# A mixture-of-experts and linear-attention block on one core: the first piece of tokens sent out earlier, a dense step ahead of the routed ones, and products of zeros on TensorE

## The chip, the cores and the metric

The kernel runs on one core of a Trainium2 chip. The metric is device time in microseconds (us) for one execution. The kernel before took 143.35 us in the median of three runs (142.49 to 145.79).

## The reference, cut to what matters

```python
xn = layernorm(x)                                   # x: 2 x 1024 x 128, so N = 2048 tokens
# attention, 16 heads of 8, linear
z = layernorm(xn) * gamma + beta
q, k, v = split(z @ Wqkv);  q = elu(q) + 1;  k = elu(k) + 1
kv = einsum('bhld,bhle->bhde', k, v)
att = einsum('bhld,bhde->bhle', q, kv) / (einsum('bhld,bhd->bhl', q, k.sum(l)) + 1e-6)
attention = xn + att @ Wout
# mixture of 8 experts, 2 for each token, at most cap = N*2*1.25/8 = 640 tokens for an expert
top_v, top_i = top_k(xn @ Wg.T, 2);  gates = softmax(top_v)
pos  = how many earlier choices, in token order, went to the same expert;  keep = pos < cap
h    = tokens of each expert @ W1;  h = gelu(h[:, :256]) * h[:, 256:];  y = h @ W2
moe  = sum over the two choices of keep * gate * y
out  = x + attention + moe
```

## The kernel before, in words

The 2048 tokens are 16 tiles of 128, in four groups of four; `xs` holds them and becomes the accumulator. VectorE and ScalarE normalise the tiles into `xa`, TensorE transposes them (L948) and makes the expert scores (L956). VectorE chooses two experts for eight tiles at a time (`choose`, L681 to L694), TensorE counts the earlier choices (`earlier_choices`), VectorE turns the counts into slot numbers (`slots`, L707 to L716), and GpSimd scatters each tile twice into a sorted table `x_slots` in HBM (L434), 32 indirect transfers in all. Before that SyncE fills the table with empty rows (L335).

Expert 0 is "dense": it is computed for all tokens and weighted by a gate that may be zero. Two of its four groups are done early, between the choices (`early_product`, `early_results`); two come at the very end. The seven other experts are "routed": when all scatters have landed, SyncE reads the sorted rows back (L351), and each expert is done in two steps, of three and two tiles of 128 slots.

A product of high accuracy is three TensorE products of halves (L935 to L937). A step is `up` (twelve such products into `bank_h`), GELU on ScalarE (L605), the product with the gate half on VectorE (L901), and `down` (L1157) into `bank_y`. ScalarE scales the results into `rows` (L588), and GpSimd scatters them, a tile at a time, to `y_rows` by token and choice, the last expert's to `y_last` (L447): 35 indirect transfers. SyncE fetches both tables (L358, L363), VectorE adds them to `xs` (L788), and SyncE stores the output (L367).

Between the choices and the routed steps lie QKV (16 tiles; L757 adds the bias, L550 takes the exponential, L763 makes the ELU), the sums into the attention state (L1047, four tiles behind QKV), and eight attention rounds of two tiles: numerators (L1088), division (L796 to L800), transposes (L1098), projection (L1105), sum (L807).

The program is written for each engine by hand, one instruction queue for each, with semaphores between them. So the order on an engine is the order in the code: an instruction that waits holds all that stand behind it on its engine.

## Time and profile before

| what | value |
| --- | --- |
| median of three runs | 143.35 us |
| profiled execution | 143.32 us, span 141.6 us |
| busy in the span: PE, DVE, ACT, POOL | 107.1, 93.2, 68.7, 75.1 us |
| mean granted TensorE clock | 0.946 |
| HBM read and written | 10.04 and 11.15 MB |

In the profile PE is TensorE, PEld its loading of weights, DVE is VectorE, ACT ScalarE, POOL GpSimd and SP SyncE; a line such as L447 is a line of the kernel. Issuing transfers does not count as busy time on SP and ACT; on POOL the indirect transfers do show, as the time in which it makes their descriptors. The span runs from the first to the last instruction; the time of an execution also holds what lies around it, 1.72 us here.

### The profile page before, as it was taken

How to read it: one execution, taken by the hardware profiler on the slowest of the kernel's cores; microseconds unless marked ns; L12 is line 12 of the kernel's file. 1: busy time of each engine (PE TensorE's matmuls, PEld its weight loads, DVE VectorE, ACT ScalarE, POOL GpSimd, SP SyncE). 2: the span in 40 equal slices, each digit the busy share in tenths (PEclk: the TensorE clock that was granted, in tenths of full speed). 3: DMA queues.
4: the chain of work that ended last, by engine and by line, in shares of the span. 5: the costliest groups of instructions: out<-in, count | busy, mean ns of one | idle time of the engine just before them, and what ended most of it. 6: DMA issues, size and time to landing. Idle time of an engine off the chain costs nothing.

```text
span 141.6 us, 2294 instructions
## 1 busy us (share of the span) xinstructions
PE 107.1 (76%) x705; PEld 96.3 (68%) x705; DVE 93.2 (66%) x299; ACT 68.7 (49%) x164; POOL 75.1 (53%) x92
## 2 busy tenths in 40 slices
PE   0039999599888884798399999999999988965000
PEld 0029766489777763686299999999999987655000
DVE  0699789945566876997346687897757330463990
ACT  0478785126658751223536566767766644410000
POOL 7700707877787787780000277877877777730000
PEclk9999999869999999999968999999999999999855
DMA  3999999999311111113990011111111111696847
GB/s 97 263 337 285 285 382 319 357 345 298 116 59 61 39 62 41 59 59 83 313 302 18 0 56 37 56 57 41 56 61 57 37 56 56 201 307 184 255 119 218
DMA packets 31980, 21.35 MB, mean 151 GB/s; under 512 B 2224, under 2 KB 29872, under 8 KB 31968
## 3 DMA queue, kind: packets, MB, share of 16 engines
q1 hardware_dynamic: 29104, 16.41, 41.0%
q0 software_dynamic: 2144, 4.53, 9.5%
q10 hardware_dynamic: 720, 0.27, 0.9%
q8 instruction: 6, 0.10, 0.3%
q14 instruction: 6, 0.05, 0.1%
HBM read 10.04 MB, written 11.15 MB: 150 GB/s over the span
## 4 chain that ended last, share of the span: by engine, by line
PE 64%; DVE 21%; issue 7%; DMA 3%; ACT 2%; DVEq 0%
PE bank_y L1157 14%; PE bank_h L935 11%; PE bank_h L937 10%; PE bank_h L936 10%; PE bank_x L1105 3%; PE bank_y L1047 3%; PE bank_x L1118 3%; DMA xs<-in_x 3%; PE bank_x L1016 3%; PE bank_y L956 2%; DVE pre L763 2%; DVE xs L788 2%; DVE stats L632 2%; PE bank_a L1088 2%; PE bank_x L1098 2%
## 5 line engine op out<-in xcount | busy, mean ns | idle before, releaser
L447 POOL DMA_INDIRECT y_rows<-rows,target_i x30 | 30.0, 999 | 25.4 <-ACT rows L588 16.9
L434 POOL DMA_INDIRECT x_slots<-xa,slot_i x32 | 32.7, 1022 | 14.3 <-issue 9.4
L901 DVE TENSOR_TENSOR hid<-gelu,bank_h 128x384 f32<-128x384 f32 (+2 forms) x32 | 16.3, 510 | 19.0 <-ACT gelu L605 18.8
L1157 PE MATMUL bank_y<-w_sb,hid 128*128 128x128 f32 x172 | 21.9, 276 | 2.3 <-issue 2.3
L1157 PEld LDWEIGHTS bank_y<-w_sb,hid 128*128 128x128 f32 x172 | 20.9, 192 | 2.8 <-issue 2.7
L935 PE MATMUL bank_h<-xg_hi,w_lo 128*128 128x384 f32 (+1 forms) x56 | 20.2, 360 | 1.3 <-DVE xg_lo L852 1.2
L605 ACT ACTIVATE gelu<-bank_h 128x384 f32<-128x384 f32 (+2 forms) x32 | 14.6, 457 | 12.0 <-PE bank_h L937 11.0
L936 PE MATMUL bank_h<-xg_lo,w_hi 128*128 128x384 f32 (+1 forms) x56 | 17.9, 320 | 0.0
L937 PE MATMUL bank_h<-xg_hi,w_hi 128*128 128x384 f32 (+1 forms) x56 | 17.9, 320 | 0.0
L588 ACT ACTIVATE rows<-bank_y,gate_slot 128x128 f32<-128x128 f32 x35 | 10.5, 364 | 10.7 <-PE bank_y L1157 10.7
L935 PEld LDWEIGHTS bank_h<-xg_hi,w_lo 128*128 128x128 f32 x56 | 11.0, 197 | 1.9 <-DVE xg_lo L852 1.6
L948 PE MATMUL bank_x<-ident,xa 128*128 128x128 f32 x16 | 4.1, 427 | 9.3 <-ACT xa L470 9.3
L936 PEld LDWEIGHTS bank_h<-xg_lo,w_hi 128*128 128x128 f32 x56 | 11.1, 198 | 0.0
L937 PEld LDWEIGHTS bank_h<-xg_hi,w_hi 128*128 128x128 f32 x56 | 11.0, 197 | 0.0
L757 DVE SCALAR_TENSOR_TENSOR pre<-bank_h,inv,bias 128x256 f32<-128x256 f32 x16 | 7.6, 481 | 5.2 <-PE bank_h L937 4.8
L948 PEld LDWEIGHTS bank_x<-ident,xa 128*128 128x128 f32 x16 | 3.2, 232 | 9.7 <-issue 8.4
L852 DVE TENSOR_TENSOR xg_lo<-bank_x,xg_hi 128x384 fp32r<-128x384 f32 (+1 forms) x14 | 6.8, 487 | 3.2 <-ACT xg_hi L577 3.0
L550 ACT ACTIVATE expo<-pre,minus_one 128x512 f32<-128x512 f32 x8 | 5.8, 722 | 6.2 <-DVE pre L757 6.2
L1047 PE MATMUL bank_y<-val,pre 128*128 128x130 f32 x32 | 6.7, 300 | 2.7 <-DVE pre L763 2.0
L935 PE MATMUL bank_h<-xT_hi,w_lo 128*128 128x512 f32 x16 | 8.3, 518 | 0.5 <-POOL xT_lo L422 0.3
L1047 PEld LDWEIGHTS bank_y<-val,pre 128*128 128x128 f32 x32 | 5.0, 189 | 5.0 <-DVE pre L763 4.0
L567 ACT ACTIVATE attT<-bank_x 128x256 f32<-128x256 f32 x8 | 3.1, 383 | 9.9 <-PE bank_x L1098 9.9
(156 smaller groups left out, 237.8 us busy)
## 6 DMA issues: line engine op xcount, KB each, us to landing
x_slots<-vacant SPq DMA_DIRECT2D x7, 340.0 KB, 6.9
rows<-x_slots SPq DMA_DIRECT2D x7, 340.0 KB, 5.7
w_raw<-in_w SPq DMA_DIRECT2D x4, 512.0 KB, 7.3
y_rows<-zeros SPq DMA_DIRECT2D x2, 1024.0 KB, 12.5
expo<-y_rows SPq DMA_DIRECT2D x8, 256.0 KB, 5.0
xs<-in_x SPq DMA_DIRECT2D x4, 256.0 KB, 4.6
y_last<-zeros SPq DMA_DIRECT2D x1, 1024.0 KB, 11.2
qT<-y_last SPq DMA_DIRECT2D x4, 256.0 KB, 4.0
```

Of the source, the lines that this page charges most:

```text
L434: nc.gpsimd.indirect_dma_start(x_slots, bass.IndirectOffsetOnAxis(ap=slot_i[:, k, t:t + 1], axis=0), xa[:, t, :], None,).then_inc(rows_out ...
L447: nc.gpsimd.indirect_dma_start(y_rows if r < R - 1 else y_last, bass.IndirectOffsetOnAxis(ap=target_i[:, n:n + 1], axis=0), rows[:, n, 0:D ...
L588: ins = nc.scalar.activation(rows[:, n, 0:D], bank_y[:, j * D:(j + 1) * D], ACT.Copy, scale=gate_slot[:, n:n + 1])
L605: nc.scalar.activation(gelu[i % 2][:, 0:cols], bank_h[2 * c][:, 0:cols], ACT.Gelu).then_inc(gelu_ready, 1)
L757: nc.vector.scalar_tensor_tensor(pre[:, t, :], bank_h[t % 4][:, 0:2 * D], inv2[:, t:t + 1], bias[:, 0:2 * D], ALU.mult, ALU.add).then_inc( ...
L901: nc.vector.tensor_tensor(hid[s % 2][:, c, 0:cols], gelu[i % 2][:, 0:cols], bank_h[2 * c + 1][:, 0:cols], ALU.mult).then_inc(hid_ready, 1)
L935: nc.tensor.matmul(dst, a_lo, b_hi, start=True, stop=False)
L936: nc.tensor.matmul(dst, a_hi, b_lo, start=False, stop=False)
L937: return nc.tensor.matmul(dst, a_hi, b_hi, start=False, stop=True)
L948: ins = nc.tensor.transpose(bank_x[g % 2][:, j * P:(j + 1) * P], xn[:, g * GROUP + j, :], ident[:, :])
L1047: ins = nc.tensor.matmul(bank_y[:, b * (D + 2):(b + 1) * (D + 2)], pre[:, t, D:2 * D], val[:, t, :], start=(t % TB == 0), stop=(t % TB == ...
L1157: ins = nc.tensor.matmul(bank_y[:, j * D:(j + 1) * D], hid[s % 2][:, c, j * P:(j + 1) * P], w2_sb[:, e, c, :], start=(c == 0), stop=(c == ...
```

## The change

It changes many places together.

- **First piece.** The choices are made for tiles 0 to 3 and then for tiles 4 to 15, instead of twice eight. A tile's partition now holds four neighbouring tokens, so loads and stores of tokens, of empty slots, of sorted rows and of results are one run in each partition; the counting of earlier choices is rewritten for that order (`earlier`, `same`, `ones_bf`). The second piece's transposes, scores and choice stand ahead of the early dense products.
- **GpSimd.** Its two elementwise subtractions go to VectorE. One more indirect transfer, into a table `spare` that nobody reads, stands ahead of the first real one. In the second row of transfers it waits for each tile's own rows (`y_evac` counts tiles), and the last two experts, not one, go to tables of their own.
- **TensorE.** 15 + 2 + 2 + 4 products of a zero tile (`busy`), which nobody reads, stand around the first transposes and scores. Sums into the attention state lag QKV by six tiles, each batch has its own bank, and the numerators have four banks. One late dense step is done as step 0, before the routed steps; the first routed expert is split into two and three tiles; `down` alternates between two banks.
- **ScalarE and VectorE.** ScalarE makes the second normalisation's root from the first variance, takes over the denominators, and keeps every second projection in `val` for a later sum. VectorE's sums of normalised tokens, kept projections, dense results and fetched results are spread over the steps by `SUMS_IN_STEP`.

```diff
-KV_LAG = 4
+KV_LAG = 6
+QUERIES_AT = {5: 0, 7: 1}
 RESULTS_AT = 2
-HALVES = 2
+CHUNKS = ((0, 4), (4, 16))
+BUSY = (15, 2, 2, 4)
 W1_IN_QKV = {4: 1}
+LOW_X_IN_QKV = {0: 2, 2: 3}
 LOW_IN_QKV = {6: 1}
-W1_IN_STEP = {(0, 0): 2, (1, 0): 3, (3, 0): 4, (5, 0): 5, (7, 0): 6, (9, 0): 7}
-LOW_IN_STEP = {(0, 1): 2, (2, 1): 3, (4, 1): 4, (6, 1): 5, (8, 1): 6, (10, 1): 7}
-SUMS_IN_STEP = {(1, 1): ("first", 0), (2, 1): ("first", 1), (3, 1): ("first", 2), (4, 1): ("first", 3),
-                (5, 1): ("early", 0), (7, 1): ("early", 1)}
+W1_IN_STEP = {(0, 1): 2, (2, 1): 3, (4, 0): 4, (6, 0): 5, (8, 0): 6, (10, 0): 7}
+LOW_IN_STEP = {(1, 1): 2, (3, 1): 3, (5, 1): 4, (7, 1): 5, (9, 1): 6, (11, 1): 7}
+SUMS_IN_STEP = {(1, 1): (("dense", 0),), (2, 1): (("first", 0), ("kept", 1)), (4, 1): (("first", 1), ("kept", 3)), (6, 1): (("first", 2), ("kept", 5)),
+                (8, 1): (("first", 3), ("kept", 7)), (10, 1): (("early", 0),), (12, 1): (("early", 1),),
+                (14, 1): (("choice", 0),), (15, 1): (("choice", 1), ("dense", 15))}
 DROPPED = 16384.0
+FIRST_PARTS = ((0, 2), (2, 3))
 PARTS = ((0, 3), (3, 2))
+LAST = 2
...
-    steps = [(e, j0, nj, r) for r, (e, j0, nj) in enumerate(routed_steps)] + all_token_steps[EARLY:]
+    steps = [all_token_steps[EARLY]] + [(e, j0, nj, r) for r, (e, j0, nj) in enumerate(routed_steps)] \
+        + all_token_steps[EARLY + 1:]
...
+    pe_pieces = [("numerators", 0), ("numerators", 1)]
+    for u in range(U + 2):
+        pe_pieces += ([("numerators", u + 2)] if u + 2 < U else []) \
+            + ([("transposes", u - 1)] if 0 <= u - 1 < U else []) \
+            + ([("projection", u - 2)] if u >= 2 else [])
...
-            pool.wait_ge(w1_hi_ready, 1)
-            nc.gpsimd.tensor_tensor(w1_lo[:, 0, :], w1_raw[:, 0, :], w1_hi[:, 0, :].bitcast(F32),
-                                    ALU.subtract).then_inc(w1_first_ready, 1)
-            pool.wait_ge(xT_hi_ready, 1)
-            nc.gpsimd.tensor_tensor(xT_lo[:, 0:512], xT[:, 0:512], xT_hi[:, 0:512].bitcast(F32),
-                                    ALU.subtract).then_inc(xT_first_ready, 1)
+
+            pool.wait_ge(vacant_ready, 2)
+            nc.gpsimd.indirect_dma_start(spare, bass.IndirectOffsetOnAxis(ap=spare_i[:, 0:1], axis=0),
+                                         vacant[:, 0, 0, :], None).then_inc(spare_stored, 16)
+            pool.wait_ge(spare_stored, 16)
 
 
             pool.wait_ge(vacant_stored, 16 * R)
-            for h in range(HALVES):
-                pool.wait_ge(xn_act_ready, (h + 1) * GH)
+            for h, (t0, t1) in enumerate(CHUNKS):
+                pool.wait_ge(xn_act_ready, t1 // GROUP)
+                pool.wait_ge(slots_ready, h + 1)
+                pool.wait_ge(gates_ready, h + 1)
                 for k in range(TOP_K):
-                    pool.wait_ge(slots_ready, TOP_K * h + k + 1)
-                    if k == 0:
-                        pool.wait_ge(gates_ready, h + 1)
-                    for t in range(h * TH, (h + 1) * TH):
+                    for t in range(t0, t1):
                         nc.gpsimd.indirect_dma_start(
                             x_slots, bass.IndirectOffsetOnAxis(ap=slot_i[:, k, t:t + 1], axis=0), xa[:, t, :], None,
                         ).then_inc(rows_out, 16)
...
-            pool.wait_ge(zeros_stored, 16 * (TOP_K + 1))
+            pool.wait_ge(zeros_stored, 16 * (TOP_K + LAST))
             for r in range(R):
-                if 2 <= r < R - 1:
+                last = r - (R - LAST)
+                if 2 <= r and last < 0:
                     pool.wait_ge(y_stored[r % 2], 16 * ST * (r // 2))
                 pool.wait_ge(target_ready, r + 1)
-                for i, (j0, nj) in enumerate(PARTS):
-                    pool.wait_ge(y_evac, len(PARTS) * r + i + 1)
-                    for n in range(r * ST + j0, r * ST + j0 + nj):
-                        nc.gpsimd.indirect_dma_start(
-                            y_rows if r < R - 1 else y_last,
-                            bass.IndirectOffsetOnAxis(ap=target_i[:, n:n + 1], axis=0), rows[:, n, 0:D], None,
-                        ).then_inc(y_stored[r % 2] if r < R - 1 else y_last_stored, 16)
+                for n in range(r * ST, (r + 1) * ST):
+                    pool.wait_ge(y_evac, n + 1)
+                    nc.gpsimd.indirect_dma_start(
+                        y_rows if last < 0 else y_last[last],
+                        bass.IndirectOffsetOnAxis(ap=target_i[:, n:n + 1], axis=0), rows[:, n, 0:D], None,
+                    ).then_inc(y_stored[r % 2] if last < 0 else y_last_stored[last], 16)
...
                     if (s, c) in LOW_IN_STEP:
                         lower_w1(LOW_IN_STEP[s, c])
-                    if (s, c) in SUMS_IN_STEP:
-                        kind, n = SUMS_IN_STEP[s, c]
+                    for kind, n in SUMS_IN_STEP.get((s, c), ()):
                         if kind == "first":
                             add_first(n)
-                        else:
+                        elif kind == "kept":
+                            add_kept(n)
+                        elif kind == "early":
+                            add_early(n)
+                        elif kind == "dense":
                             if n == 0:
                                 dense_gates()
-                            add_early(n)
-                if s >= 1:
-                    add_dense(s - 1)
-
-            add_dense(S - 1)
-            for k in range(TOP_K):
+                            add_dense(n)
+                        else:
+                            for g in range(G):
+                                add_rows(("choice", n, g), g, fetched_in[n][g], fetched[:, n, :, :])
+
+            for i in range(LAST):
                 for g in range(G):
-                    add_rows(("choice", k, g), g, fetched_in[k][g], fetched[:, k, :, :])
-            for g in range(G):
-                add_rows(("last", g), g, last_in[g], fetched_last)
+                    add_rows(("last", i, g), g, last_in[i][g], fetched_last[i + 2 - LAST])
...
+            def stay_busy(n):
+
+                for _ in range(n):
+                    nc.tensor.matmul(bank_h[2][:, :], busy[:, 0:P], busy[:, :], start=True, stop=True)
+
+            pe.wait_ge(busy_ready, 1)
+            stay_busy(BUSY[0])
             pe.wait_ge(ident_ready, 1)
             transpose_group(0)
+            stay_busy(BUSY[1])
+            pe.wait_ge(small_in, 16 * 5)
+            logits_group(0)
             transpose_group(1)
-            pe.wait_ge(wsmall_ready, 1)
-            logits_group(0)
+            stay_busy(BUSY[2])
             logits_group(1)
-            transpose_group(2)
-            transpose_group(3)
+            stay_busy(BUSY[3])
...
+                    if c == 1 and s >= 1 and s + 1 < S and steps[s + 1][3] is not None:
+                        if s == 2:
+                            down(1)
...
-            for piece in pieces:
+            for piece in pe_pieces[2:]:
                 attention_piece(*piece)
-            pe.wait_ge(val_ready, T)
-            transpose_slots(0)
-            for s in range(S):
-                if s == first_dense:
+            up(0)
+            transpose_slots(1)
+            down(0)
+            for s in range(1, S):
+                if s == S - 1:
                     down(s - 1)
                 up(s)
-                if s >= 1 and s != first_dense:
+                if 3 <= s < S - 1:
                     down(s - 1)
...
```

Three places in the queues show it. The first is GpSimd from the end of its constants to the rows of results; `x_slots` is the sorted table. Before:

```order
L419 TENSOR_TENSOR w_lo<-w_raw,w_hi 128x512 [waits w1_hi_ready]
L422 TENSOR_TENSOR xT_lo<-pre,xT_hi 128x512 [waits xT_hi_ready]
L434 DMA x_slots<-xa,slot_i 8576x136 [waits slots_ready,gates_ready,xn_act_ready,vacant_stored]
L434 DMA x_slots<-xa,slot_i 8576x136 x7
L434 DMA x_slots<-xa,slot_i 8576x136 [waits slots_ready]
L434 DMA x_slots<-xa,slot_i 8576x136 x7
L434 DMA x_slots<-xa,slot_i 8576x136 [waits gates_ready,slots_ready,xn_act_ready]
L434 DMA x_slots<-xa,slot_i 8576x136 x7
L434 DMA x_slots<-xa,slot_i 8576x136 [waits slots_ready]
L434 DMA x_slots<-xa,slot_i 8576x136 x7
```

and now:

```order
L453 DMA spare<-vacant,spare_i 128x136 [waits vacant_ready]
L465 DMA x_slots<-xa,slot_i 8576x136 [waits slots_ready,xn_act_ready,gates_ready,vacant_stored,spare_stored]
L465 DMA x_slots<-xa,slot_i 8576x136 x7
L465 DMA x_slots<-xa,slot_i 8576x136 [waits gates_ready,slots_ready,xn_act_ready]
L465 DMA x_slots<-xa,slot_i 8576x136 x23
L478 DMA y_rows<-rows,target_i 5376x128 [waits y_evac,target_ready,zeros_stored]
L478 DMA y_rows<-rows,target_i 5376x128 [waits y_evac] x4
```

The two subtractions are gone, a transfer into `spare` stands ahead, and the scatters go as 8 and 24 instead of four times 8.

The second is TensorE behind the last projection (`bank_h2` and `bank_h3` take products, `bank_x0` the transposed rows). Before:

```order
L1105 MATMUL bank_x0<-wout_sb,attT1 128x128 [waits acc_added,attT_ready]
L1105 MATMUL bank_x0<-wout_sb,attT1 128x128
L1118 MATMUL bank_x0<-ident,rows 128x128 [waits acc_added,rows_in0,val_ready]
L1118 MATMUL bank_x0<-ident,rows 128x128 x2
L935 MATMUL bank_h0<-xg_hi0,w1_lo 128x384 [waits w1_lo_ready,xg_lo_ready]
L936 MATMUL bank_h0<-xg_lo0,w1_hi 128x384
L937 MATMUL bank_h0<-xg_hi0,w1_hi 128x384
```

and now, from the second half of step 0's products on:

```order
L993 MATMUL bank_h2<-xT_hi,w1_lo 128x512 [waits proj_kept,acc_added]
L994 MATMUL bank_h2<-xT_lo,w1_hi 128x512
L995 MATMUL bank_h2<-xT_hi,w1_hi 128x512
L993 MATMUL bank_h3<-xT_hi,w1_lo 128x512
L994 MATMUL bank_h3<-xT_lo,w1_hi 128x512
L995 MATMUL bank_h3<-xT_hi,w1_hi 128x512
L1211 MATMUL bank_x0<-ident,rows 128x128 [waits qT_ready,rows_in0]
L1211 MATMUL bank_x0<-ident,rows 128x128
L1257 MATMUL bank_y<-w2_sb,hid0 128x128 [waits w2_in0,att_ready,hid_ready]
L1257 MATMUL bank_y<-w2_sb,hid0 128x128 x7
L993 MATMUL bank_h0<-xg_hi0,w1_lo 128x256 [waits gelu_ready,hid_ready,w1_lo_ready,xg_lo_ready]
L994 MATMUL bank_h0<-xg_lo0,w1_hi 128x256
```

The first routed products stood directly behind the transposed rows; now a dense step's products and results stand around those transposes.

The third is VectorE between the first two routed steps (`hid` is the hidden product, `xg_lo` a lower half of the next step's operand). Before, from the first expert's second product on:

```order
L901 TENSOR_TENSOR hid<-gelu,bank_h 128x384 [waits gelu_ready]
L727 TENSOR_TENSOR w_lo<-w_raw,w_hi 128x512 [waits w1_hi_ready]
L901 TENSOR_TENSOR hid<-gelu,bank_h 128x256 [waits gelu_ready]
L852 TENSOR_TENSOR xg_lo<-bank_x,xg_hi 128x384 [waits xg_hi_ready]
L871 SCALAR_TENSOR_TENSOR gate_pair<-rows 128x10 [waits rows_in1]
L874 TENSOR_REDUCE gate_slot<-gate_pair 128x5 [waits dve_step]
```

and now:

```order
L958 TENSOR_TENSOR hid<-gelu,bank_h 128x256 [waits gelu_ready]
L777 TENSOR_TENSOR w_lo<-w_raw,w_hi 128x512 [waits w1_hi_ready]
L894 TENSOR_TENSOR gate_dense<-chosen,xa 128x16
L895 TENSOR_TENSOR gate_part<-chosen,xa 128x16 [waits dve_step]
L896 TENSOR_TENSOR gate_dense<-gate_dense,gate_part 128x16 [waits dve_step]
L897 TENSOR_TENSOR gate_dense<-gate_dense,kept 128x16 [waits dve_step]
L943 SCALAR_TENSOR_TENSOR xs<-bank_y,gate_dense,xs 128x128 [waits acc_added,down_done,dve_step]
L943 SCALAR_TENSOR_TENSOR xs<-bank_y,gate_dense,xs 128x128 [waits acc_added]
L943 SCALAR_TENSOR_TENSOR xs<-bank_y,gate_dense,xs 128x128 x2
L958 TENSOR_TENSOR hid<-gelu,bank_h 128x384 [waits down_done,gelu_ready]
L912 TENSOR_TENSOR xg_lo<-bank_x,xg_hi 128x384 [waits xg_hi_ready]
```

The gates of the dense expert and four sums now stand ahead of the next hidden product and of the next operand.

## Rows read from the trace of the kernel before

**Rows 1.** Timeline, GpSimd: start us, us, engine, line, operation [idle before <- releaser].
```profile
21.60 1.34 POOL L434 DMA_INDIRECT x_slots<-xa,slot_i  x1 [4.84 <-DVE slot_i L714]
...
62.79 0.97 POOL L434 DMA_INDIRECT x_slots<-xa,slot_i  x1 [0.30 <-issue]
80.35 0.96 POOL L447 DMA_INDIRECT y_rows<-rows,target_i  x1 [16.60 <-ACT rows L588]
...
124.55 0.97 POOL L447 DMA_INDIRECT y_last<-rows,target_i  x1 [0.30 <-issue]
```

**Rows 2.** Timeline, SyncE's queue of transfers, whole span.
```profile
4.24 9.66 SPq L335 DMA_DIRECT2D x_slots<-vacant  x7
...
65.11 5.86 SPq L351 DMA_DIRECT2D rows<-x_slots  x7
...
129.95 2.14 SPq L363 DMA_DIRECT2D qT<-y_last  x4
```

**Rows 3.** The page's transfers: line, queue, count, KB each, us from issue to landing.
```profile
qT<-y_last SPq DMA_DIRECT2D x4, 256.0 KB, 4.0
```

**Rows 4.** Timeline, VectorE, end of the span.
```profile
130.63 4.89 DVE L788 TENSOR_TENSOR xs<-xs,expo 128x512 f32<-128x512 f32 x8
135.44 2.48 DVE L788 TENSOR_TENSOR xs<-xs,qT 128x512 f32<-128x512 f32 x4
```

**Rows 5.** Timeline, VectorE and TensorE, first 21 us.
```profile
4.68 0.87 DVE L632 BATCH_NORM_STATS2 stats<-xs 128x6 f32<-128x128 f32 x4 [3.65 <-DMA xs<-in_x]
...
11.30 3.48 PE L956 MATMUL bank_y<-wg_sb,pre 128*128 128x8 f32 x16
...
15.93 0.92 DVE L688 TENSOR_TENSOR chosen<-eq,xa 128x64 f32<-128x64 f32 x1
...
20.49 0.17 DVE L714 TENSOR_TENSOR slot_i<-slot,no_slot 128x8 int32<-128x8 f32 x1
```

**Rows 6.** Chain of waits, 40 to 72 us: start us, us, what.
```profile
43.78 0.48 DVE pre L757
...
48.19 0.48 DVE pre L757
...
52.41 0.73 PE bank_y L1047 x4
...
68.75 0.43 DVE xs L807
...
71.01 0.44 PE bank_h L935
```

**Rows 7.** Stretches: busy us of each engine (instructions), granted TensorE clock, DMA share, GB/s.
```profile
71.60:75.00 3.40, 3.40 (x14) 3.30 (x13) 0.98 (x2) 1.28 (x3) 0.00 (x0) 0.52 0.98 249
82.30:88.60 6.30, 6.30 (x51) 6.26 (x51) 5.02 (x14) 4.32 (x13) 4.78 (x6) 1.00 0.12 42
```

**Rows 8.** Chain of waits, the dense steps at the end.
```profile
120.00 0.61 ACT gelu L605
120.62 0.70 DVE hid L901
...
122.63 0.23 PE bank_h L936
...
124.48 1.78 PE bank_y L1157 x16
```

**Rows 9.** Timeline, ScalarE, a switch of its activation table.
```profile
14.88 1.28 ACT L516 ACT_TABLE_LOAD   x1
16.18 0.20 ACT L516 ACTIVATE unused<-eps 128x1 f32<-128x1 f32 x1
```

**Rows 10.** Timeline, VectorE, gates and sums of an early dense tile.
```profile
91.55 0.18 DVE L820 TENSOR_TENSOR gate_dense<-chosen,xa 128x16 f32<-128x16 f32 x1
...
92.41 1.14 DVE L830 SCALAR_TENSOR_TENSOR xs<-y_early,gate_dense,xs 128x128 f32<-128x128 f32 x4
```

561 lines of the change are left out of this document (316 added, 245 removed).

## The prediction

> **What bounds the kernel now.** The profiled execution took 143.32 us, 1.72 us more than its span of 141.6, and the median of the three runs is 143.35, so the sum below is made on the span and 1.72 is added at the end. I read first the shares by engine: no engine is the bound throughout (TensorE 76%, VectorE 66%, GpSimd 53%). So I read next where the chain of waits hands over, and then the timelines of the two queues which that chain does not name.
>
> GpSimd makes two long rows of indirect transfers. The 32 into the slots start at 21.60 and at 62.79, one every (62.79 - 21.60) / 31 = 1.33 us; the 35 out of the experts start at 80.35 and at 124.55, one every 1.30 us [rows 1]. Nothing behind the first row starts before it is over: SyncE issues the loads of the sorted tokens at 65.11, 2.3 us after the last scatter's start, and the fetch of the last expert's results at 129.95, 5.4 us after it [rows 2]. After the fetch VectorE is the late one: eight sums of earlier results fill 130.63 to 135.5, the last four end at 137.9, and 3.7 us later the span ends [rows 4].
>
> TensorE has its own chain beside it. QKV advances by two pairs of tiles in 48.19 - 43.78 = 4.41 us, the sums into the attention state end at 53.14, and the attention's last sum at 69.18, after 16.0 us for two states and eight rounds; the first routed product starts at 71.01 [rows 6]. From there an expert takes 6.3 us, all of it TensorE busy, for 5 scatters: 1.26 us each, just under GpSimd's 1.30 [rows 7]. So from the first routed rows on both chains run abreast, and GpSimd's ends last. What counts is when its second row starts without a hole, and what follows its last scatter.
>
> **The change part by part.**
>
> *The first scatter.* Before, VectorE chooses experts for eight tiles after 16 logit passes that start at 11.30 and take 3.48, and the first slot numbers are ready at 20.66 [rows 5]. Now four tiles are enough. The logits (8 passes) are ready before VectorE is: its statistics start at 4.68, four groups cost about 1.25 each (0.87 of it in that row), two normalisations 0.9 each, one round trip to ScalarE 0.7, so its choice starts at about 12.2. From there to the slot numbers it was 20.66 - 14.78 = 5.9; the one operation of 0.92 among its like of 0.23 goes with GpSimd's two elementwise products, which are removed, so 5.2 [rows 5]. Slot numbers at 17.4; the gap to the first scatter was 0.9 [rows 1, 5], and it starts at 18.4, 3.2 us earlier. The products of zeros lie in front of this on TensorE, which waits there anyway: the first 15, at twice a dense product's 0.23 [rows 8], end at about 8, when the first group is normalised (4.68 + 2 x 1.25 + 0.9), so they cost nothing. If they raise the clock, 8 logit passes at 0.22 [rows 5] become 0.9 us shorter, and that gains nothing on this term, since VectorE is late next. The extra scatter into a spare row lies in GpSimd's idle time before 18.4. If that cover is gone it costs one scatter, 1.3.
>
> *The second piece.* Eight scatters last until 18.4 + 8 x 1.33 = 29.0. The second piece's gates then have behind them the transposes of groups 2 and 3, a choice over twelve tiles, two hidden products (0.70 each, [rows 8]) and two switches of the activation table. I get 28.9 to 30.5 and charge a hole of 0.7. The last scatter starts at 18.4 + 31 x 1.33 + 0.7 = 60.3, the loads go out at 62.6. The load in front of the first routed product took at most 69.3 - 65.1 = 4.2; now each partition is one run instead of five, and I take 3: tokens at 65.6, bounds 64.6 to 66.8.
>
> *QKV and attention.* The early products are hardly earlier: ScalarE has three switches of the table between its last early GELU and the first exponential, at 1.28 to 1.30 each [rows 9]; QKV starts at 32.5 instead of 33.0. With the sums into the state six tiles behind instead of four, the cycle of 2.2 per pair opens, and a pair is bounded by VectorE's own work, about 1.75; I take 1.85 and three moved subtractions of 0.7. The last sums end at 50.8 instead of 53.1. In the attention, the first state is made under QKV (1.1 off), four of the eight numerators run early, two of them ahead of the second state, and the denominators go to ScalarE. TensorE keeps about 8.5 us of work and 2.7 of waits at both ends: 62.0 instead of 69.2. Ends for this term: 60.0 (no wait) and 63.7 (of the old 16.0 only the state, 1.1, and two numerators, 2.0, are off).
>
> *The dense step that comes first.* It puts 12 products at about 0.23 (2.8), then 0.61 and 0.70 for GELU and product, then 1.78 for its results [rows 8] ahead of the routed steps: 62.0 + 2.8 + 1.4 + 1.8 = 68.0 for the first routed product, against 71.01. The tokens (65.6) arrive under it.
>
> *Rows for GpSimd.* The first step has two tiles, so two rows leave at about 73. The third hangs on VectorE: behind the first routed step's second product now stand a weight subtraction (0.7), four gate operations (91.55 to 92.41: 0.86) and four sums (1.14, [rows 10]), 2.7 us during which the next step's operand waits. Counted from 68.0: 2.8 to that product's end, 2.7 for those, 1.1 for the next product and operand (74.6), 2.3 for the third step's first products (it has a transposition between), 1.3 results, 0.3 scaling, 0.9 to the transfer, as before the first scatter: 79.4. Its like was 80.35 + 2 x 1.27 = 82.9. So 32 further scatters at 1.30 start the last at 121.0, against 124.55 [rows 1]. TensorE delivers 5 rows per 6.3 us, so they don't starve again.
>
> *The tail.* TensorE's twelve remaining steps end at 74.6 + 6 x 6.3 + 1.3 = 113.7, the last dense one at 119.7, and the sums of earlier results are put between the last steps, so they no longer stand before the last four. Left are: the last scatter until it is stored (2.3 and 5.4 are the two values seen, [rows 1, 2]; I take 2.6, nearest the undisturbed one, since the eight big fetches are now 10 us earlier), the fetch (4.0 in the median [rows 3]; from 2.3, what a scatter takes at best, to 4.0, I take 3.2), 1.6 for its other three, 0.6 for the last sum, 3.7 out [rows 4]: 11.7 against 17.05. Bounds 9.8 and 14.9.
>
> **Sum.** 121.0 + 11.7 = 132.7 of span, 134.4 us with the 1.72; the forecast is 134.
>
> The Trainium skill's "ScalarE: Activation LUTs", section "What ACT_TABLE_LOAD costs", speaks against the change, which goes from five switches to seven: it puts a switch at 2.66 us, a drain added to the load. The trace does not agree: the load starts where the operation before it ends and the next starts 1.30 later [rows 9].
>
> **The rivals.**
> - *The TensorE chain is quicker* (no waits in attention, 60.0, and a tail at its lower bound): 134.4 - 2.0 - 1.9 = 130.5. For it: many waits are removed that I kept a part of. Chance 0.17.
> - *The first scatter still waits for the empty slots.* These are issued from 4.24 on for 9.66 us [rows 2], and may have been what ended the wait at 21.60. If they land as late as before, tokens arrive 3.2 later, at 68.8, ahead of the dense step's results on TensorE, and the routed work starts at 70.9: 137.2. Against it: one run per partition. Chance 0.10.
> - *The clock falls in the hole of 1.4 us before the dense results.* After the interrupted work of 69.3 to 71.6 a stretch of 3.4 us shows a granted 0.52, the level of 1.2 GHz [rows 7]. The same again costs 1.7: 136. Chance 0.05.
> - *A switch of the table costs twice its row.* The three before the first exponential would put QKV and all behind it 3 x 1.3 later: 138. The trace so far speaks against it [rows 9]; the page named above would have it so. Chance 0.02.
> - *The second piece is late.* If its gates come at 36, behind the GELUs, every us beyond 29.8 moves the tokens one for one; past 65.6 + 1.6 it moves the end too, 4.6 us: 139, and with the sums of earlier results then late as well about 141.5, no measurable change. Chance 0.05.
> - *Slower.* GpSimd now waits for every single row instead of once per part. A transfer that really waits starts about 0.9 after its release, as the first scatter, against 0.30 after its predecessor [rows 1]. If each of 33 paid the difference, 33 x 0.6 = 19.8: 154. It decides only if a wait that is already met costs as much as one that isn't; the starts at part borders before, 1.27 apart like the others, speak against it. Chance 0.03.
>
> The forecast itself has 0.58, for 131.5 to 137. A change of less than 2%, 140.5 to 146.2, is about what a measurement of this kernel cannot tell from none. Range: the forecast's ends, the quicker rival's middle and the dearer ones up to 139 give 129 to 139. Faster 0.92, same 0.05, slower 0.03.
>
> **What would show it.** First slot scatter near 18.4, last near 60.3; loads issued near 62.6; a first dense product near 62.0 and a routed one near 68.0; a hole on GpSimd after the second row's second transfer, ending near 79.4; last scatter near 121.0; VectorE's last four sums released by their fetch and not by VectorE itself. The prediction is wrong if the third row leaves before 76 or after 82, or if the last sums wait for anything but the fetch.

## The result, and the profile after

The changed kernel takes 136.4 us in the median of ten runs (134.33 to 139.22), the one before 143.44 beside it; the ratio is 0.947, with a 95% interval of 0.941 to 0.952. The forecast was 134.0 with a range of 129 to 139, so the sign, the size and the range hold, and the median lies 2.4 us above the forecast. The ratios here and below compare undisturbed executions (134.33 to 136.08 us for this kernel), and the traced one, 138.73 us with a span of 137.0, is 3 us longer than the middle one of these; so totals are taken from ratios, and the trace is read for what follows what and for intervals.

GpSimd first; this answers to [rows 1] (timeline: start us, us, engine, line, operation, idle before and what ended it).

```profile
18.72 1.25 POOL L465 DMA_INDIRECT x_slots<-xa,slot_i  x1 [10.16 <-DVE slot_i L764]
...
27.90 0.97 POOL L465 DMA_INDIRECT x_slots<-xa,slot_i  x1 [0.30 <-issue]
32.25 0.97 POOL L465 DMA_INDIRECT x_slots<-xa,slot_i  x1 [3.38 <-DVE xa L751]
...
62.32 0.97 POOL L465 DMA_INDIRECT x_slots<-xa,slot_i  x1 [0.31 <-issue]
...
75.62 0.97 POOL L478 DMA_INDIRECT y_rows<-rows,target_i  x1 [12.34 <-ACT rows L637]
...
81.02 0.97 POOL L478 DMA_INDIRECT y_rows<-rows,target_i  x1 [3.16 <-ACT rows L637]
...
115.43 1.47 POOL L478 DMA_INDIRECT y_last<-rows,target_i  x1 [0.30 <-ACT rows L637]
...
123.85 0.96 POOL L478 DMA_INDIRECT y_last<-rows,target_i  x1 [0.30 <-issue]
```

The first scatter is 2.9 us earlier than before, but behind the eighth stands a hole of 3.38, so the row of 32 ends only 0.5 us earlier. The second row has its third transfer, from which it runs without a hole, at 81.02. At 115.43 a transfer takes 1.47 instead of 0.97, and three of the five behind it take as long.

SyncE's queue, beside [rows 2]:

```profile
64.64 3.20 SPq L380 DMA_DIRECT2D rows<-x_slots  x7
111.34 3.80 SPq L387 DMA_DIRECT2D expo<-y_rows  x8
121.42 1.75 SPq L392 DMA_DIRECT2D pre<-y_last  x4
128.02 1.75 SPq L392 DMA_DIRECT2D qT<-y_last  x4
```

The last fetch goes out 4.17 us after the last scatter's start; it was 5.40.

TensorE, beside [rows 6] (the same columns; a dense product spans 512 columns):

```profile
7.57 0.63 PE L1007 MATMUL bank_x<-ident,xa 128*128 128x128 f32 x4 [0.26 <-ACT xa L501]
...
23.91 0.63 PE L995 MATMUL bank_h<-xT_hi,w_hi 128*128 128x512 f32 x1
24.34 0.63 PE L993 MATMUL bank_h<-xT_hi,w_lo 128*128 128x512 f32 x1
...
34.34 0.41 PE L993 MATMUL bank_h<-wqkv_hi,xT_lo 128*128 128x384 f32 x1 [1.22 <-DVE hid L782]
...
62.97 0.48 PE L993 MATMUL bank_h<-xT_hi,w_lo 128*128 128x512 f32 x1
...
67.73 0.44 PE L1211 MATMUL bank_x<-ident,rows 128*128 128x128 f32 x2 [1.78 <-DMA rows<-x_slots]
...
69.71 0.37 PE L993 MATMUL bank_h<-xg_hi,w_lo 128*128 128x256 f32 x1
```

The early products follow each other by 24.34 - 23.91 = 0.43 us, against 0.23 from 27.2 on. QKV starts at 34.34, the first dense product at 62.97, and behind the dense products TensorE waits 1.78 us for the sorted rows. For most of that time the hidden product of the dense step is not ready either: VectorE ends it at 67.31, and the rows come at 67.73.

VectorE, beside [rows 4, 5]:

```profile
13.83 0.19 DVE L743 TENSOR_TENSOR assigned<-chosen 128x32 bf16<-128x32 f32 x1
...
16.60 0.19 DVE L757 TENSOR_SCALAR drop<-bank_h 128x32 f32<-128x32 f32 x1 [2.08 <-PE bank_h L1040]
...
25.10 0.26 DVE L743 TENSOR_TENSOR assigned<-chosen 128x96 bf16<-128x96 f32 x1
...
28.52 0.69 DVE L782 TENSOR_TENSOR hid<-gelu,bank_h 128x512 f32<-128x512 f32 x1 [1.34 <-ACT gelu L526]
...
31.29 0.18 DVE L751 TENSOR_TENSOR xa<-xa,gap_exp 128x12 f32<-128x12 f32 x1
...
131.34 0.69 DVE L856 TENSOR_TENSOR xs<-xs,qT 128x512 f32<-128x512 f32 x1 [2.98 <-DMA qT<-y_last]
132.50 2.00 DVE L856 TENSOR_TENSOR xs<-xs,qT 128x512 f32<-128x512 f32 x3 [0.46 <-DMA qT<-y_last]
```

The choices of the first piece are made at 14.0, and the slot numbers wait until 16.60 for counts. Those of the second are made at 25.4, but its gates come at 31.47, behind the hidden products (L782), which wait for GELUs of the early products. The last sums wait for the last fetch and end at 134.5.

Stretches, beside [rows 7] (busy us of PE, PEld, DVE, ACT, POOL with their instructions; granted clock; share of the transfer engines; GB/s):

```profile
10.00:13.00 3.00, 1.79 (x14) 1.29 (x13) 2.19 (x16) 2.97 (x6) 0.00 (x0) 1.00 1.04 396
13.00:16.00 3.00, 2.90 (x12) 1.99 (x13) 1.31 (x9) 2.99 (x10) 0.00 (x0) 0.58 1.05 373
...
22.00:25.00 3.00, 3.00 (x7) 2.01 (x7) 2.65 (x12) 0.00 (x0) 2.39 (x3) 0.50 1.15 343
...
28.00:31.00 3.00, 3.00 (x28) 2.56 (x26) 2.33 (x9) 2.97 (x7) 0.87 (x1) 1.00 1.10 345
...
117.00:120.00 3.00, 1.28 (x6) 0.73 (x4) 2.19 (x4) 1.13 (x2) 2.43 (x2) 1.00 1.01 350
```

The granted clock is 0.50, the level of 1.2 GHz, from about 14 to 27; before it fell TensorE had worked in pieces, busy 1.79 of 3 us. Near the end the transfer engines are full.

### The profile page after: what moved, and what is told of

Its sections match the earlier page's. It is cut to its first block, busy times and chain, and to the rows that moved or that the text cites. A ratio compares the mean times of both kernels' runs of the same rounds, so it can differ in the third digit from the quotient of the medians.

```text
span 137.0 us, 2374 instructions
## 1 busy us (share of the span) xinstructions
PE 110.8 (81%) x730; PEld 97.4 (71%) x730; DVE 92.4 (67%) x281; ACT 75.9 (55%) x184; POOL 74.8 (55%) x94
## 4 chain that ended last, share of the span: by engine, by line
PE 42%; POOL 21%; DMA 16%; issue 8%; DVE 5%; ACT 3%; SPq 2%; POOLq 1%; ACTq 0%
POOL x_slots L465 17%; PE bank_h L993 7%; PE bank_h L995 7%; PE bank_h L994 7%; PE bank_a L1257 6%; PE bank_y L1257 6%; DMA w_raw<-in_w 5%; POOL y_last L478 4%; PE bank_a L1016 4%; DMA qT<-y_last 3%; DMA y_last<-rows,target_i 3%; PE bank_x L1211 3%; DMA rows<-x_slots 2%; DMA x_slots<-xa,slot_i 2%; PE bank_x L1007 1%
## 5 line engine op out<-in xcount | busy, mean ns | idle before, releaser
L958 DVE TENSOR_TENSOR hid<-gelu,bank_h 128x256 f32<-128x256 f32 (+2 forms) x32 | 16.2, 510 | 11.4 <-ACT gelu L652 11.4
L652 ACT ACTIVATE gelu<-bank_h 128x256 f32<-128x256 f32 (+2 forms) x32 | 14.7, 458 | 11.1 <-PE bank_h L995 10.4
L993 PE MATMUL bank_h<-xg_hi,w_lo 128*128 128x256 f32 (+1 forms) x56 | 19.6, 350 | 1.1 <-DVE xg_lo L912 1.1
L995 PE MATMUL bank_h<-xg_hi,w_hi 128*128 128x256 f32 (+1 forms) x56 | 17.4, 311 | 0.0
L994 PE MATMUL bank_h<-xg_lo,w_hi 128*128 128x256 f32 (+1 forms) x56 | 17.3, 310 | 0.0
L1257 PE MATMUL bank_a<-w_sb,hid 128*128 128x128 f32 x96 | 12.1, 276 | 2.1 <-DVE hid L958 2.1
L478 POOL DMA_INDIRECT y_last<-rows,target_i x10 | 11.7, 1172 | 3.0 <-issue 2.4
L1257 PEld LDWEIGHTS bank_a<-w_sb,hid 128*128 128x128 f32 x96 | 11.4, 192 | 2.5 <-DVE hid L958 2.5
L1257 PE MATMUL bank_y<-w_sb,hid 128*128 128x128 f32 x76 | 9.8, 275 | 0.0
L1257 PEld LDWEIGHTS bank_y<-w_sb,hid 128*128 128x128 f32 x76 | 9.5, 192 | 0.0
```

Of the source, the lines that this page charges most:

```text
L478: nc.gpsimd.indirect_dma_start(y_rows if last < 0 else y_last[last], bass.IndirectOffsetOnAxis(ap=target_i[:, n:n + 1], axis=0), rows[:, n ...
L652: nc.scalar.activation(gelu[i % 2][:, 0:cols], bank_h[2 * c][:, 0:cols], ACT.Gelu).then_inc(gelu_ready, 1)
L958: nc.vector.tensor_tensor(hid[s % 2][:, c, 0:cols], gelu[i % 2][:, 0:cols], bank_h[2 * c + 1][:, 0:cols], ALU.mult).then_inc(hid_ready, 1)
L993: nc.tensor.matmul(dst, a_lo, b_hi, start=True, stop=False)
L994: nc.tensor.matmul(dst, a_hi, b_lo, start=False, stop=False)
L995: return nc.tensor.matmul(dst, a_hi, b_hi, start=False, stop=True)
```

## The experiments

Each kernel is the changed one with one edit, the last two with two and three. Ratios are against the kernel before; the changed kernel has 0.947. Times within an execution are from one trace each.

**The zero products left out.**

```diff
-BUSY = (15, 2, 2, 4)
+BUSY = (0, 0, 0, 0)
```

> All 23 products of zeros are left out; nobody reads them, so the output stays the same. Theory A (they give nothing that reaches the end): the first transposes and scores run at about 0.27 and 0.22 each as in the kernel before, the choice starts some 0.7 us later, but the first counts no longer stand behind four zero products of 0.43, so the first slot scatter stays at 18.7 +- 0.6 and the time within 1% of 136.4. Rival B (they buy the clock of the whole front): the stretch from 13.7 to 27.4 is no worse with them than without, the first scatter comes at 20.5 or later, and the end moves by 1.5 us or more, to 138 or more.

Ratio 0.954 (0.951 to 0.957), 137.22 us. The timeline of TensorE, and the page's row of the granted clock in 40 slices of the span (in tenths):

```profile
7.52 1.09 PE L1007 MATMUL bank_x<-ident,xa 128*128 128x128 f32 x4 [7.52 <-ACT xa L501]
...
24.28 0.63 PE L994 MATMUL bank_h<-xT_lo,w_hi 128*128 128x512 f32 x1
24.71 0.63 PE L995 MATMUL bank_h<-xT_hi,w_hi 128*128 128x512 f32 x1
```

```profile
PEclk9999999999999999999999999999999999999555
```

The first transposes take 1.09 us instead of 0.63, and until 26.8 the early products follow by 0.43: TensorE runs at the lower level all through the front, although the row shows 9 there. The Trainium skill's "TensorE: Matmul & The Clock Gate", section "Wait — 56ns, not 53.3ns?", gives 426.7 ns between products of 512 columns at 1.2 GHz; the rows' 0.43 agrees. The first scatter comes at 17.62, earlier than theory A's 18.1, and the ratio's point is 0.7% (1.0 us) above the changed kernel's, with intervals that just overlap; neither theory had both. In the traces the zero products give nothing: without them the hole behind the eighth scatter is 4.29, but the last scatter (62.10) and the first routed product (69.37) come 0.2 and 0.3 us earlier than with them. If they give anything, it is in executions in which the clock rises earlier than at 27 us, such as those with the held fetch and with three tables below; that is not shown.

**Only the four ahead of the first counts left out.**

```diff
-BUSY = (15, 2, 2, 4)
+BUSY = (15, 2, 2, 0)
```

> Only the last four products of zeros, those ahead of the first counts, are left out. Theory A (they hold the first counts back): counts at about 14.5 instead of 16.2, first slot scatter at about 17.0 instead of 18.7; the second piece comes earlier by less than that, so the hole between the 8th and 9th scatter grows from 3.4 to 4 or 5 us, and the last slot scatter moves by 0 to 1.7 us; time 135 to 136.4. Rival B (these four hold the clock for the passes behind them): the transposes and scores of the second piece, 0.23 each so far, take longer or start later, the 9th scatter comes after 32.5, and the time is 137.5 or more.

Ratio 0.946 (0.943 to 0.949): no difference. The first scatter starts at 17.14, as theory A has it, released by the landing of the empty slots, and the last one at 60.76; the hole is 3.02 and did not grow, as theory A had it do. So these four products hold the first scatter by 1.6 us. The ratio shows no gain from it, although in this trace all that follows is earlier too (first routed product 68.44, end of the span 134.6 instead of 137.0).

**The second piece ahead of the early products on three queues.**

```diff
             for h in range(2):
                 early_product(0, 0, h)
+            earlier_choices(1)
...
                 early_product(0, 1, h)
-            earlier_choices(1)
...
             choose(1)
+            gates(1)
+            slots(1)
             early_hidden(0, 0)
             early_hidden(0, 1)
-            slots(1)
-            gates(1)
...
+            gap_power(1)
             early_gelus(0, 0)
...
             early_gelus(0, 1)
-            gap_power(1)
```

> The second piece's counts go on TensorE ahead of the second early product, its gates and slot numbers on VectorE ahead of both early hidden products, its exponential on ScalarE ahead of the first early GELU (which also leaves out two switches of the table). Theory A (the hole of 3.4 us is the order of the queues): counts at about 25.6, gates and slot numbers by 28.5, no hole above 0.5 behind the 8th scatter, last slot scatter at 59.0 to 59.8 instead of 62.3, sorted tokens at 64.5 instead of 67.7, first routed product at 67.2 to 68.2 instead of 69.7, time 134.2 to 135.0 (1.0 to 1.6% less). Rival B (the hole is the slow clock of the second piece's transposes and scores): the 9th scatter stays after 31 and the time within 0.5%. Rival C (the TensorE chain is the later one): the hole goes, the first dense product stays at 63, the first routed one moves by no more than 1 us and the end by less than 0.7.

Ratio 0.947 (0.944 to 0.950), no difference. GpSimd's timeline:

```profile
28.66 1.36 POOL L465 DMA_INDIRECT x_slots<-xa,slot_i  x1 [0.30 <-issue]
30.33 0.97 POOL L465 DMA_INDIRECT x_slots<-xa,slot_i  x1 [0.30 <-issue]
...
60.57 0.97 POOL L465 DMA_INDIRECT x_slots<-xa,slot_i  x1 [0.30 <-issue]
```

The hole is gone. This trace alone does not show that the order did it, since the clock was at 0.99 in 19 to 22 us, where the second piece's scores are made; the same order with three tables, further down, shows it at the lower level. The edit also leaves out two switches of the activation table. The last slot scatter is 1.75 us earlier, but its landing took 2.96 until the loads went out instead of 2.32, so the tokens reach TensorE only 1.3 us earlier, at 66.44. The ratio does not follow, although the traced span does (133.7 instead of 137.0). Theory A holds for the hole and fails for the ratio; rival C fails too, since the first dense product moved to 61.48 and TensorE waits 1.97 for these rows.

**Pieces of 8 and 8 tiles.**

```diff
-CHUNKS = ((0, 4), (4, 16))
+CHUNKS = ((0, 8), (8, 16))
```

> Pieces of 8 and 8 tiles instead of 4 and 12; all else as in the changed kernel. Theory A (what the small first piece gains is lost in the hole behind it): first slot scatter at 20.5 to 21.5 instead of 18.7, no hole, last one at 61.8 to 62.8 as now (62.3); early products, QKV and the first dense product 1 to 2 us later; time 136 to 138. Rival B (the small first piece is worth its 3 us): last slot scatter at 64.5 or later, time 139 or more. Rival C: the pieces don't matter at all and TensorE's chain is as early as now, time within 0.5% of 136.4.

(In `earlier_choices` of the first piece the products within a group stand first here; their number is the same.) Ratio 0.976 (0.971 to 0.980), 4 us slower than the changed kernel. GpSimd's timeline, and TensorE's with QKV's start:

```profile
21.50 1.25 POOL L465 DMA_INDIRECT x_slots<-xa,slot_i  x1 [12.94 <-DVE slot_i L764]
...
43.25 1.08 POOL L465 DMA_INDIRECT x_slots<-xa,slot_i  x1 [0.30 <-issue]
...
63.34 0.97 POOL L465 DMA_INDIRECT x_slots<-xa,slot_i  x1 [0.30 <-issue]
```

```profile
36.85 0.41 PE L993 MATMUL bank_h<-wqkv_hi,xT_lo 128*128 128x384 f32 x1 [1.34 <-DVE hid L782]
```

No hole (43.25 is the second piece's first scatter), and a last slot scatter 1.0 us later; theory A put the time at 136 to 138, and is wrong (140.63), and rival B has the time but not the place (64.5 or later). What is lost beside that 1.0 is on TensorE: QKV starts 2.5 us later, and the first routed product 2.0 later, at 71.73. The small first piece brings the whole front forward, not only GpSimd's row. The traced spans differ by only 1.8 us (138.8 and 137.0), and the mean clock is 0.892 to 0.913 in all executions of this kernel, against 0.899 to 0.952 in the changed one's; so a part of the 4 us may be the clock.

**The lag of the state's sums as before.**

```diff
-KV_LAG = 6
+KV_LAG = 4
```

> Sums into the attention state lag QKV by four tiles as in the kernel before, instead of six. Theory A (the lag opens the cycle of a pair, 2.2 to 1.85, as the prediction has it): state sums end 1.5 to 2.5 us later than 52.0, first dense product at 64.5 to 65.5 instead of 63.0, first routed product at 70.5 to 71.5, ratio 0.953 to 0.962. Rival B (the wait for the sorted tokens at 67.7 and the tail hide it): QKV ends later, but the first routed product moves by less than 1 us and the ratio stays at 0.944 to 0.951. Rival C (the lag does nothing): state sums end within 0.5 of 52.0.

Ratio 0.964 (0.959 to 0.970), 2.5 us slower. TensorE's timeline:

```profile
29.41 0.41 PE L993 MATMUL bank_h<-wqkv_hi,xT_lo 128*128 128x384 f32 x1 [0.91 <-DVE hid L782]
...
62.27 0.48 PE L993 MATMUL bank_h<-xT_hi,w_lo 128*128 128x512 f32 x1
```

From QKV's start to the first dense product are 62.27 - 29.41 = 32.9 us, against 62.97 - 34.34 = 28.6. It is 28.6 to 28.7 in every kernel here with a lag of six, whether QKV starts at 30.64 or at 36.85, so the front is not what makes the difference. In this execution the front is early (QKV at 29.41), so the places that theory A named came out earlier than it said; its mechanism holds, and the ratio is just above its 0.953 to 0.962.

**One, two or three tables for the last experts.**

```diff
-LAST = 2
+LAST = 1
```

> One table for the last expert instead of two for the last two, as in the kernel before. Theory A (the second table is what shortens the tail): the eight fetches go out some 6.3 us later, at about 117.5, land at about 128, the last table's fetch goes out at about 129, and the end comes 3 to 5 us later, ratio 0.970 to 0.985. Rival B (what the second table gains it gives back by putting its own fetch beside the last scatters): ratio 0.940 to 0.957.

```diff
-LAST = 2
+LAST = 3
...
-        fetched_last = (pre[:, 0:T // 2, :].rearrange("p t (h d) -> p (t h) d", d=D),
+        fetched_last = (pre[:, T // 2:T, :].rearrange("p t (h d) -> p (t h) d", d=D),
+                        pre[:, 0:T // 2, :].rearrange("p t (h d) -> p (t h) d", d=D),
...
```

> Tables of their own for the last three experts instead of two (a third megabyte of zeros at the start, four more sums at the end). Theory A (the collision with the eight fetches is what the tail loses): these go out at about 104.5 instead of 111.0 and have landed by 116; the last table's fetch goes out 2.3 to 3 after the last scatter; time 1 to 2.5 us less, ratio 0.930 to 0.941. Rival B (the collision only moves, and VectorE's four more sums of 0.65 come on top): last scatter no earlier, ratio 0.945 to 0.960.

One table: ratio 0.960 (0.953 to 0.967), 1.9 us slower. Three: 0.942 (0.934 to 0.949), not distinguishable from two. SyncE's timeline with one, and with three:

```profile
118.33 4.13 SPq L387 DMA_DIRECT2D expo<-y_rows  x8
128.31 1.74 SPq L392 DMA_DIRECT2D qT<-y_last  x4
```

```profile
102.80 3.88 SPq L388 DMA_DIRECT2D expo<-y_rows  x8
112.90 7.34 SPq L393 DMA_DIRECT2D pre<-y_last  x8
125.60 1.74 SPq L393 DMA_DIRECT2D qT<-y_last  x4
```

With one table the last fetch goes out 6.07 us after the last scatter (122.24), with three 4.92 after it (120.68). By the ratio the second table is worth 1.9 us, less than theory A's 3 to 5. The traces do not show where: with one table the last fetch waits 1.9 us longer behind the last scatter, but none of the transfers before it takes 1.47, and from the third row of results (its scatter starts at 81.38) to the end of the span are 55.9 us, against 56.0. With a third table the eight fetches are out of the way, but the gap behind the last scatter is no smaller, now beside two megabytes of the earlier tables. So theory A of the third table fails at that gap; the ratio lies between its range and its rival's, and its interval reaches into both.

**Half of the eight fetches.** The second choices of experts 1 to 5 are neither fetched nor added.

```diff
-            for k in range(TOP_K):
+            for k in range(1):
                 for g in range(G):
...
-                (14, 1): (("choice", 0),), (15, 1): (("choice", 1), ("dense", 15))}
+                (14, 1): (("choice", 0),), (15, 1): (("dense", 15),)}
```

> Leaves out the fetch of the second choices (four of the eight fetches of y_rows, 1 MB of 2) and their four sums; so the second choice of experts 1 to 5 is missing from the output. Theory A (the eight fetches occupy the transfer engines, so that the results of the last two experts land late): the fetch of the second last table goes out at 117 to 119.5 instead of 121.4, that of the last one 2.3 to 3.2 after the last scatter's start instead of 4.2 to 5.6, and the time falls by 1.3 to 3 us, to a ratio of 0.926 to 0.938 against the kernel before (0.947 now). Rival B (the scatters are slow by themselves there): both stay as they are within 0.5 us and the ratio stays at 0.943 to 0.950, since the four sums left out lie under a fetch.

Ratio 0.929 (0.919 to 0.940), 2.5 us less. The transfers that were issued from 106 us on (count, median us from issue to landing), in the changed kernel and in this one:

```profile
y_last<-rows,target_i POOLq DMA_INDIRECT x10, 6.0
y_rows<-rows,target_i POOLq DMA_INDIRECT x4, 2.3
```

```profile
y_last<-rows,target_i POOLq DMA_INDIRECT x10, 3.7
y_rows<-rows,target_i POOLq DMA_INDIRECT x6, 2.3
```

In both, a scatter into `y_rows` lands 2.3 us after its issue; the ten into the last tables, beside or behind the fetches, take 6.0, and with half the fetches 3.7. From the second last expert's last scatter to the fetch of its table are 121.99 - 118.09 = 3.9 us instead of 6.0 (121.42 - 115.43), and the last fetch goes out 128.09 - 124.71 = 3.38 after the last scatter instead of 4.17. From the third row (83.60) to the end of the span (137.1) are 53.5 us instead of 56.0, which is the 2.5 of the ratio. That is theory A in the ratio and in kind; its places, 117 to 119.5 and 2.3 to 3.2, were too good. The Trainium skill's "DMA: Bandwidth & Descriptors", section "Queues, rings and completion order", has each transfer engine take turns between the queues that have work; the trace agrees in so far as a scatter's landing grows with what is fetched beside it.

**The second last table's fetch held back.**

```diff
                 sp.wait_ge(y_last_stored[i], 16 * ST)
+                sp.wait_ge(y_last_stored[LAST - 1], 16 * ST)
```

> The fetch of the second last expert's table waits until the last expert's scatters have landed, so that nothing is fetched beside the last two of these. Theory A (that fetch slows them): from the last scatter's start to the issue of the last fetch 2.3 to 3.2 us instead of 4.2 to 4.6; but both tables, 2 MB, are then fetched one behind the other at some 350 GB/s, 6 us, so the end comes 0 to 2 us later, ratio 0.945 to 0.962 against the kernel before (0.947 now). Rival B (the eight earlier fetches do it): that gap stays above 3.8 and the ratio is 0.955 to 0.970.

Ratio 0.942 (0.936 to 0.947), not distinguishable from the changed kernel. The last fetches go out at 124.63 and 126.47, the first 3.44 after the last scatter (121.19): between the theories. What makes the rest of the delay is not shown: the transfer engines are nearly idle then (share 0.20 in 121 to 122 us, 0.00 in the next), and 0.5 of it is the last scatter itself, which takes 1.50. What the last scatter gains, the first sum of the held table loses (it waits 4.39).

**The first dense step's sums one step later.**

```diff
-SUMS_IN_STEP = {(1, 1): (("dense", 0),), (2, 1): (("first", 0), ("kept", 1)), ...
+SUMS_IN_STEP = {(2, 1): (("dense", 0), ("first", 0), ("kept", 1)), ...
```

> The gates and the four sums of the first dense step stand one step later on VectorE, behind the operand of the third routed step instead of ahead of it. Theory A (they hold that operand by the 2.7 us that the prediction charged, less what lies under TensorE's work): third row of results 9.3 to 10.3 us after the first routed product instead of 11.3, ratio 0.935 to 0.942. Rival B (the hold is covered by the second half of the step before): third row 10.7 to 11.2 us after it, ratio 0.943 to 0.951. Rival C (the results' bank now waits for the sums): third row later than 11.3 after it, ratio 0.947 to 0.955.

Ratio 0.953 (0.947 to 0.959); the point is 0.6% above the changed kernel's, and the intervals overlap. The third row comes 81.50 - 69.67 = 11.83 us after the first routed product, against 81.02 - 69.71 = 11.31: rival C. Ahead of the operand these sums hold it up by only 0.27 us; behind it the results of the third step wait for them (the sums end at 79.09, the results start at 79.19).

**The two ends together.** The reorder of three queues with three tables, and the same without the four products at the counts (the last edit shown, in the second kernel alone):

```diff
-LAST = 2
+LAST = 3
...
             choose(1)
+            gates(1)
+            slots(1)
             early_hidden(0, 0)
...
-BUSY = (15, 2, 2, 4)
+BUSY = (15, 2, 2, 0)
```

> The second piece ahead on three queues (as in e3) and three tables for the last three experts (as in f8) together. Theory A (what one frees in front, the other lets through in the tail): no hole between the 8th and 9th slot scatter, first row of results at 73 to 74.5, the eight fetches at 102.5 to 104, last scatter at 119.3 to 120.5, time 133.0 to 134.5, ratio 0.925 to 0.937. Rival B (the tail is bound by what the fetches move beside the last scatters): 4.5 us or more from the last scatter to the last fetch, ratio 0.938 to 0.947.

> As the kernel before this one in the list, and without the four products of zeros ahead of the first counts. Theory A: first slot scatter at 17.1 to 17.8 (not below, since the empty slots land then), last one at 58.3 to 59.5, time 0.3 to 1.2 us less than with the four. Rival B (the slot scatters are not what the end waits for any more): same time within 0.3%, with a longer wait of the sorted tokens for TensorE or of the results for the fetches.

Ratios 0.954 (0.948 to 0.960) and 0.951 (0.947 to 0.954): neither beats the changed kernel. The first kernel's clock in 40 slices, and its ninth scatter:

```profile
PEclk9995555599999999999999999999999999996555
```

```profile
29.86 0.97 POOL L466 DMA_INDIRECT x_slots<-xa,slot_i  x1 [0.52 <-issue]
```

The clock is at 0.50 until nearly 28 us and there is still no hole, so the order alone removes it. In this kernel no theory had the ratio; TensorE's dense products end at 66.14, and it then waits for no row, so the tokens are no longer what it waits for, and the gap from the last scatter (122.88) to the last fetch (127.45) is 4.57 as rival B has it. In the second the slot scatters run from 17.34 to 58.67, as theory A has it, 3.65 us earlier at the end than in the changed kernel, and the ratio's point is 0.5 us below the first's, with intervals that overlap. The ratios show no gain from the front; the traced spans do (133.9 instead of 136.2 and, in the changed kernel, 137.0). None of the versions that leave nothing out is distinguishably better than the changed kernel.

## Why the prediction was right, step by step

**The first scatter** (18.4, measured 18.72) is right for a wrong reason: the choice began 0.9 earlier than I had it (11.29), and the slot numbers then waited 2.08 for counts that stood behind four zero products. I had called all zero products free. Leaving these four out gives 17.14.

**The second piece's hole** (0.7) was mis-sized: 3.38 here. It is no fixed cost, but comes of the order of the queues and the lower clock together. The kernels with the held fetch and with the later dense sums have the same front as this one; here are their clocks in 40 slices, in this order, and their ninth scatters:

```profile
PEclk9997579999999999999779999999999999997555
PEclk9999555599999999999999999999999999985555
```

```profile
29.64 0.97 POOL L466 DMA_INDIRECT x_slots<-xa,slot_i  x1 [0.30 <-issue]
32.38 0.97 POOL L465 DMA_INDIRECT x_slots<-xa,slot_i  x1 [3.36 <-DVE xa L751]
```

In the first the clock is back at 1.00 by 20 us, and there is no hole. So it goes in all nine traces with this order and these pieces: where TensorE is at the lower level until 25 to 28 us, the hole is 2.80 to 4.29 (six traces, in one of them by the spacing of its products), and where that is over by 20 us, there is none (three). With the other order there is none at the lower level either, as shown above. The prediction had the order's links, but not the clock.

**Tokens** (65.6, bounds 64.6 to 66.8) came at 67.7, outside the bounds, by that hole. **QKV and attention** (62.0) ended at 62.97, inside its ends; the lag alone is worth more than I gave it, 4.2 us against the 2.3 that I took for this stage. But QKV began at 34.34 instead of 32.5, so that two misses cancel, and the place is in part luck. **The first routed product** (68.0) came at 69.71: 1.0 of these 1.7 us is the later start of the dense products. The rest is mostly the tokens: I had them arrive under the dense step, and they arrived 1.78 after its products' end, 0.4 after the hidden product was ready.

**The third row** (11.4 after the first routed product, measured 11.31) fits link by link: VectorE's subtraction at 72.50, gates and sums until 75.28, the operand's products at 76.34, their results at 78.78. But the 2.7 that VectorE is held are no price: TensorE worked meanwhile and waited only 0.60. With the sums moved away the operand is ready 0.27 earlier (its subtraction starts at 75.47 instead of 75.74, released by ScalarE), and the results start 0.4 later.

**The pace** (1.30) was (123.85 - 81.02) / 32 = 1.34. The whole excess is the four transfers of about 1.5; without their 2.05 extra it would be 1.27. **The tail** (11.7, bounds 9.8 and 14.9) was 137.0 - 123.85 = 13.15, against 17.05. Its mis-sized term is the landing of the last scatter, 4.17 where I had 2.6, because "the eight big fetches are now 10 us earlier". They were issued at 111.34, but fill the engines until about 120, and the second last table's own fetch comes at 121.42. Halving the eight brought the term to 3.38, and holding that fetch back to 3.44; neither alone gives 2.6. Two other misses cancel, which is luck: the four last sums take 3.16 where I had 2.2, and from them to the end are 2.5 where I had 3.7.

**The forecast's total.** The traced span is 4.3 us above the sum of 132.7: 1.7 up to the first routed product, 1.2 of pace and 1.5 of tail, less 0.1 at the third row. Undoing single parts gives what they are worth here by the ratios: the small first piece 4, the lag 2.5, the second table 1.9, the zero products 1.0 us, the last within the noise. These 9.4 are more than the 7.6 gained, so they overlap, or other parts cost something; which, no run tells. What the dense step's place ahead of the routed steps and the spare transfer are worth was not tried.

**The rivals.** The late second piece came in part: its gates were ready at 31.47, and by that rival's rule, one for one beyond 29.8, the tokens come at 67.3, just past the 67.2 from which the end moves. The empty slots did not hold the first scatter: where nothing else does, they release it at 17.14. A fall of the clock came, but in this trace not in the hole that I named; it came in the front. In two other traces it came there as well: with the held fetch, after a wait of 2.96 us for the tokens, the granted clock is 0.58 in 66 to 68 us, and with half the fetches, after 1.96, it is 0.50 in 70 to 72. The first routed product then follows the tokens by 2.80 and 3.52 us instead of 1.98. Switches of the table cost what the row showed, not twice that: a load of 1.28 at 28.50, and the next operation at 29.80. Waits for single rows cost nothing: the transfers follow by 0.30 as before. The signs of being wrong did not come: the third row left at 81.02, within 76 to 82, and the last sums waited for their fetch.

What stays open is how early the front was in the changed kernel's other executions, to which the ratios compare. In the traces the end follows the front: from the third row to the end of the span are 54.0 to 56.4 us in the changed kernel (56.0) and in every version that leaves out none of the output's work, while the third row comes anywhere from 78.35 to 83.02. If it was 56.0 there too, an execution with a span of 134.0 had its third row at about 78, nearly as with three tables (78.46), where there is no hole; that is an estimate from these rows, and no run shows it.

## What to carry to other kernels

When a transfer is moved earlier, price not only when it starts but until when it fills the engines, and who writes beside it. An instruction that nobody waits for is free only as long as nothing that somebody waits for stands behind it on its queue. Take a clock from the spacing of like instructions before believing a column that shows it. Hold a place in a trace against the end of that same execution, not against a ratio taken over others.

## What was not expected of the hardware

**A granted clock that reads full.** Without zero products it reads 1.00 all through the front, where products of 512 columns follow by 0.43 us. With them it falls to 0.50, and they follow by the same 0.43. So a mean clock is not comparable between kernels that differ in this: it was 0.957 to 0.962 without them, and 0.899 to 0.952 with them, and yet the ratio's point is lower with them.

**How long the lower level lasts.** It differs between executions of like fronts. In the changed kernel it ends at 27 us, with the held fetch by 20 (above), and with three tables, whose row of 40 slices follows, too.

```profile
PEclk9998559999999999999999999999999999996555
```

Of the changed kernel's executions, the one with a mean of 0.952 took 134.33 us, four with 0.923 to 0.929 took 135.7 to 136.1, and the traced one, with 0.910, took 138.73.

**Long transfers on GpSimd.** In most traces one to four scatters near the end take 1.4 to 1.5 us instead of 0.97 (115.43 above). With one table none does, though eight fetches run beside them, nor with half the fetches or with the second piece ahead. Single ones stand elsewhere too (1.44 at 45.68 with the second piece ahead, 1.42 at 81.50 with the later dense sums). No run tells what holds them.
